# Centring x and W2 ahead of the first layer norm, splitting messages in PSUM, and zeroing two sums in one pass of 512-byte pieces

## The diff under test

A table row becomes four parts of 64 floats: source sums, destination sums, x + b2, and x + b2 less its mean over the features. Both sums are zeroed at the start by four DMAs of 512-byte pieces, and no scatter begins before all four have landed; the steps with a shared sum are gone. In the first stage VectorE also sums x + b2 per node and scales the sum, and ScalarE makes the centred copy with eight activations a step; the store of x then writes 512-byte pieces. W2 is centred once, so that the MLP's output plus the centred x has a mean of zero, and the two reductions and two subtractions per step ahead of the first layer norm's squares are gone. Gathers and node loads read rows of 1,024 instead of 768 bytes. The message and the rest of its split stay in the PSUM bank that held the projections. The core of the diff:

```diff
-    ROW = 3 * F
+    ROW = 4 * F
...
-        return table[0:P * COLS, :].rearrange("(p j) w -> p j w", p=P)[:, bass.ds(k * J, J), F:2 * F]
+        return table[0:P * COLS, :].rearrange("(p j) w -> p j w", p=P)[:, bass.ds(k * J, J), 2 * F:4 * F]
...
-            def clear_sums(part, first, runs, zeroed):
-                place = table.rearrange("(p r) w -> p r w", p=P)[:, bass.ds(first, runs), part * F:(part + 1) * F]
-                sp.dma_start(place, zeros[:, 0:F].unsqueeze(1).to_broadcast([P, runs, F])).then_inc(zeroed, 16)
+            def clear_sums(quarter):
+                place = table.rearrange("(p r) w -> p r w", p=P)[:, quarter * RP // 4:(quarter + 1) * RP // 4, 0:2 * F]
+                sp.dma_start(place, zeros[:, 0:2 * F].unsqueeze(1).to_broadcast([P, RP // 4, 2 * F])).then_inc(
+                    S["sums_zeroed"], 16)
...
-            clear_sums(0, 0, RP // 2, S["as_zeroed"])
+            clear_sums(0)
+            clear_sums(1)
...
-            clear_sums(0, RP // 2, RP // 2, S["as_zeroed"])
+            clear_sums(2)
+            clear_sums(3)
             load_x(0, 0)
-            sp.dma_start(table[N:NT, :].rearrange("(p r) w -> p r w", p=32)[:, :, F:2 * F],
-                         zeros[0:32, 0:F].unsqueeze(1).to_broadcast([32, (NT - N) // 32, F])).then_inc(S["ad_zeroed"], 16)
-            sp.wait_ge(S["as_zeroed"], 32)
+            sp.dma_start(table[N:NT, :].rearrange("(p r) w -> p r w", p=32)[:, :, 2 * F:4 * F],
+                         zeros[0:32, 0:2 * F].unsqueeze(1).to_broadcast([32, (NT - N) // 32, 2 * F])).then_inc(S["spare_zeroed"], 16)
+            sp.wait_ge(S["sums_zeroed"], 16 * 4)
 
             def sums_step(i, off):
                 load_attr(i, off + 2)
                 load_x(i, off + 1)
-                store_x(i, off - 1)
+                store_x(i, off - 2)
                 store_same(i, off - 1)
 
-            def shared_step(i, off):
-                k, s = at(i, off)
-                sums_step(i, off)
-                reuse(sp, chain[1]["scatter"], 16 * G * k)
-                clear_sums(2, 2 * ZR * k, ZR, S["ad_zeroed"])
-
-                sp.wait_ge(chain[0]["scatter"], 16 * G * k + 16 * G)
-                clear_sums(2, 2 * ZR * k + ZR, ZR, S["ad_zeroed"])
-
             for n in range(4):
-                shared_step(0, n)
-            with sp.Fori(1, SHARED // 4) as i:
-                for n in range(4):
-                    shared_step(i, n)
-            clear_acc(0)
-            with sp.Fori(SHARED // 4, SB // 4 - 1) as i:
-                clear_acc(i - SHARED // 4 + 1)
+                sums_step(0, n)
...
+            with sp.Fori(1, PIECES) as i:
+                clear_acc(i - 1)
                 for n in range(4):
                     sums_step(i, n)
             clear_acc(PIECES - 1)
-            for k in range(SB // 4 * 4 - 4, SB + 2):
+            for k in range(4 * PIECES, SB + 3):
...
-            def shared_step(i, off):
-                k, s = at(i, off)
-                reuse(pool, chain[1]["scatter"], 16 * G * k)
-                scatter(0, sums, 0, i, off)
-
-                pool.wait_ge(chain[0]["scatter"], 16 * G * k + 16 * G)
-                scatter(1, sums, 1, i, off)
-
-            pool.wait_ge(S["as_zeroed"], 32)
+            pool.wait_ge(S["sums_zeroed"], 16 * 4)
             for n in range(4):
-                shared_step(0, n)
-            with pool.Fori(1, SHARED // 4) as i:
-                for n in range(4):
-                    shared_step(i, n)
-            pool.wait_ge(chain[1]["scatter"], 16 * G * SHARED)
-            pool.wait_ge(S["ad_zeroed"], 16 * (2 * SHARED + 1))
-            with pool.Fori(SHARED // 4, SB // 4) as i:
+                sums_step(0, n)
+            with pool.Fori(1, SB // 4) as i:
...
+            def centre_x(i, off):
+                k, s = at(i, off)
+                n = rows(k)
+                act.wait_ge(S["x_mean"], k + 1)
+                for j in range(J):
+                    last = nc.scalar.activation(x_b[s][0:n, (2 * j + 1) * F:(2 * j + 2) * F],
+                                                x_b[s][0:n, 2 * j * F:(2 * j + 1) * F], ACT.Identity,
+                                                bias=mean_x[s][0:n, j:j + 1])
+                last.then_inc(S["x_dev"], 1)
...
-                act.wait_ge(S[pre + "dev"], k + 1)
+                act.wait_ge(S["res"], quad_of(k, 0) + (1 if pre == "e_" else 3))
...
-                                               rows_in[0:n, c * ROW:c * ROW + 2 * F], ident[0:n, 0:n])
+                                               rows_in[0:n, c * ROW + F:c * ROW + 3 * F], ident[0:n, 0:n])
...
-                    last = nc.tensor.matmul(y_ps[v][0:n, c * F:(c + 1) * F], hT[q][:, c * n:(c + 1) * n], w2[:, :],
+                    last = nc.tensor.matmul(y_ps[v][0:n, c * F:(c + 1) * F], hT[q][:, c * n:(c + 1) * n], w2c[:, :],
...
-                reuse(pe, S["msg"], k)
+                reuse(pe, S["msg_split"], k)
...
+            nc.vector.tensor_reduce(total_w[:, :], w2[:, :], AX_X, ALU.add).then_inc(S["w2_tot"], 1)
+            dve.wait_ge(S["w2_tot"], 1)
+            nc.vector.scalar_tensor_tensor(out=w2c[:, :], in0=total_w[:, 0:1].to_broadcast([HID, F]), scalar=-1.0 / F,
+                                           in1=w2[:, :], op0=ALU.mult, op1=ALU.add).then_inc(S["weights_made"], 1)
...
-            def split(name, value, i, off):
-                k, s = at(i, off)
-                w = tiles(k) * F
-                high, mid, low = (parts[s][:, part, 0:w] for part in range(3))
-                nc.vector.tensor_copy(high, value[:, 0:w]).then_inc(S[name + "_high"], 1)
+            def split(name, value, rest, i, off):
+                k, s = at(i, off)
+                t = tiles(k)
+                value, rest = value[:, 0:t, :], rest[:, 0:t, :]
+                high, mid, low = (v3(parts[s][:, part, 0:t * F]) for part in range(3))
+                nc.vector.tensor_copy(high, value).then_inc(S[name + "_high"], 1)
                 dve.wait_ge(S[name + "_high"], k + 1)
-                nc.vector.tensor_tensor(left[:, 0:w], value[:, 0:w], high, ALU.subtract).then_inc(S[name + "_left"], 1)
+                nc.vector.tensor_tensor(rest, value, high, ALU.subtract).then_inc(S[name + "_left"], 1)
                 dve.wait_ge(S[name + "_left"], k + 1)
-                nc.vector.tensor_copy(mid, left[:, 0:w]).then_inc(S[name + "_mid"], 1)
+                nc.vector.tensor_copy(mid, rest).then_inc(S[name + "_mid"], 1)
                 dve.wait_ge(S[name + "_mid"], k + 1)
-                nc.vector.tensor_tensor(low, left[:, 0:w], mid, ALU.subtract).then_inc(S[name + "_split"], 1)
-
-            def sums_step(i, off, part):
+                nc.vector.tensor_tensor(low, rest, mid, ALU.subtract).then_inc(S[name + "_split"], 1)
...
+                x_row = v3(x_b[s][0:n, :], 2 * F)[:, :, 0:F]
+                nc.vector.tensor_tensor(x_row, v3(x_in[s][0:n, :]), b2r[0:n, :].unsqueeze(1).to_broadcast([n, J, F]),
                                         ALU.add).then_inc(S["x_made"], 1)
-
-            dve.wait_ge(S["consts"], 16 * 6)
+                dve.wait_ge(S["x_made"], k + 1)
+                nc.vector.tensor_reduce(total_x[s][0:n, :], x_row, AX_X, ALU.add).then_inc(S["x_tot"], 1)
+                dve.wait_ge(S["x_tot"], k + 1)
+                reuse(dve, S["x_dev"], k - 1)
+                nc.vector.tensor_scalar(out=mean_x[s][0:n, :], in0=total_x[s][0:n, :], scalar1=-1.0 / F, scalar2=None,
+                                        op0=ALU.mult).then_inc(S["x_mean"], 1)
...
-                nc.vector.tensor_tensor(v[:, :, 0:F], v[:, :, 0:F], v[:, :, 2 * F:3 * F],
+                nc.vector.tensor_tensor(v[:, :, F:2 * F], v[:, :, 0:F], v[:, :, F:2 * F],
...
-                                        v3(tile[0:n, 0:c * ROW], ROW)[:, :, F:2 * F], ALU.add).then_inc(S["res"], 1)
+                                        v3(tile[0:n, 0:c * ROW], ROW)[:, :, 3 * F:4 * F], ALU.add).then_inc(S["res"], 1)
...
-            def deviate(pre, i, off):
-                k = at(i, off)[0]
-                if not exists(k):
-                    return
-                n, c = size(pre, k)
-                dve.wait_ge(S["res"], quad_of(k, 0) + (1 if pre == "e_" else 3))
-                nc.vector.tensor_reduce(total[pre][0:n, 0:c], v3(res[pre][0:n, 0:c * F]), AX_X,
-                                        ALU.add).then_inc(S[pre + "tot"], 1)
-                dve.wait_ge(S[pre + "tot"], k + 1)
-                nc.vector.scalar_tensor_tensor(out=v3(dev[pre][0:n, 0:c * F]),
-                                               in0=total[pre][0:n, 0:c].unsqueeze(2).to_broadcast([n, c, F]),
-                                               scalar=-1.0 / F, in1=v3(res[pre][0:n, 0:c * F]), op0=ALU.mult,
-                                               op1=ALU.add).then_inc(S[pre + "dev"], 1)
...
-                nc.vector.tensor_tensor(msg[:, 0:t * F].rearrange("p (g h f) -> p g h f", g=t, f=FH),
```

(117 more changed lines are left out.)

## The computation

```python
edge_index = jnp.stack([src, dst])
# layer 0: edge features are summed at both ends of each edge, then an MLP of width 128
agg = jnp.zeros((100000, 64)).at[src].add(edge_attr).at[dst].add(edge_attr)
y = jax.nn.relu(jnp.concatenate([x, agg], axis=1) @ W1 + b1) @ W2 + b2
x = layernorm(x + y)          # over the 64 features, eps 1e-5, no scale or shift
# layer 1: messages from dst, weighted, summed at src
q, k, v = (jnp.einsum('nhf,hfg->nhg', x.reshape(n, 4, 16), W) for W in (Wq, Wk, Wv))
alpha = (q[dst] * k[dst]).sum(-1) / 4 * (edge_weight * edge_weight_n2)[:, None]
out = segment_sum(alpha[:, :, None] * v[dst], src, n).reshape(n, 64)
x = layernorm(x + out)
```

## Where the time went without the edit

| what | before |
|---|---|
| median of three runs | 3277.89 us |
| profiled execution: own time, span | 3272.91 us, 3271.2 us |
| GpSimd busy (POOL) | 2533.9 us, 77% |
| VectorE busy (DVE) | 1830.6 us, 56% |
| TensorE busy (PE) | 1579.7 us, 48% |
| ScalarE busy (ACT) | 749.9 us, 23% |
| first table scatter, last table scatter start | 129.8 us, 1684.9 us |
| GpSimd in 700 to 1400 us: busy in 371 scatters, idle between | 587.5 us, 113.1 us |
| GpSimd gathers, second stage: busy, idle before them | 397.2 us, 134.6 us |
| two table-zeroing DMAs at the start | 12,672 KB each, 61.7 us to land |

### Its profile

How to read it: one execution, slowest core, us unless ns; L and a number is a source line. 1 busy time by engine, 2 the same in 40 slices (tenths; PEclk the granted TensorE clock), 3 DMA queues, 4 the chain that set the end, 5 groups by cost and what they waited for, 6 DMA issues and landing times. The chain is left out here.

```text
span 3271.2 us, 48803 instructions
## 1 busy us (share of the span) xinstructions
PE 1579.7 (48%) x14858; PEld 1251.4 (38%) x14858; DVE 1830.6 (56%) x5119; ACT 749.9 (23%) x1866; POOL 2533.9 (77%) x1673
## 2 busy tenths in 40 slices
PE   1122243333333333333218888878887888883000
PEld 0122232333333333333216666566665666652000
DVE  1233354444444444444417766777676776675998
ACT  0000000000000000000014444444444444442222
POOL 0255688888888888888876888888888888886998
PEclk9555555555555555555559888888888888886555
DMA  9988865555555556556444555555555555563687
GB/s 208 197 164 162 194 120 107 94 102 106 104 92 108 102 92 119 92 98 112 71 98 120 122 123 122 125 146 141 142 141 145 151 141 143 141 152 84 227 301 258
DMA packets 607214, 446.95 MB, mean 137 GB/s; under 512 B 494722, under 2 KB 514402, under 8 KB 607178
## 3 DMA queue, kind: packets, MB, share of 16 engines
q1 hardware_dynamic: 411304, 343.85, 35.4%
q0 software_dynamic: 187664, 76.94, 23.5%
q10 hardware_dynamic: 8210, 25.75, 1.9%
HBM read 229.34 MB, written 217.04 MB: 136 GB/s over the span
## 5 line engine op out<-in xcount | busy, mean ns | idle before, releaser
L438 POOL DMA_INDIRECT table<-pays,targets x391 | 629.0, 1609 | 301.3 <-DMA table<-zeros 127.4
L438 POOL DMA_INDIRECT acc<-pays,targets x391 | 649.8, 1662 | 135.5 <-issue 123.5
L438 POOL DMA_INDIRECT table<-payd,targetd x391 | 607.5, 1554 | 146.3 <-issue 117.7
L475 POOL DMA_INDIRECT edge_rows<-table,gidx x391 | 397.2, 1016 | 134.6 <-issue 113.1
L748 PE MATMUL pair<-parts,sames 128*128 128x64 bf16 x5856 | 272.0, 216 | 354.0 <-issue 237.7
L748 PEld LDWEIGHTS pair<-parts,sames 128*128 128x128 bf16 x5856 | 247.2, 113 | 401.9 <-issue 390.3
L748 PE MATMUL pair<-parts,samed 128*128 128x64 bf16 x2928 | 172.9, 241 | 433.1 <-DVE samed L930 433.1
L803 PE MATMUL pair<-xaT,w 128*128 128x512 f32 x588 | 364.1, 705 | 0.0
L814 PE MATMUL pair<-w,hT 128*128 128x64 f32 x2350 | 338.8, 294 | 0.0
L814 PEld LDWEIGHTS pair<-w,hT 128*128 128x128 f32 x2350 | 333.0, 218 | 1.6
L748 PEld LDWEIGHTS pair<-parts,samed 128*128 128x128 bf16 x2928 | 157.5, 130 | 448.3 <-DVE samed L930 448.3
(11 more groups left out here) (108 smaller groups left out, 3120.2 us busy)
## 6 DMA issues: line engine op xcount, KB each, us to landing
node_rows<-table SPq DMA_DIRECT2D x97, 768.0 KB
same_kept<-sames SPq DMA_DIRECT2D x97, 320.0 KB, 3.9
sames<-same_kept SPq DMA_DIRECT2D x97, 320.0 KB, 3.2
table<-zeros SPq DMA_DIRECT2D x2, 12672.0 KB, 61.7
table<-zeros SPq DMA_DIRECT2D x24, 1056.0 KB
acc<-zeros SPq DMA_DIRECT2D x22, 1152.0 KB, 6.3
node_out<-in_x SPq DMA_DIRECT2D x97, 256.0 KB, 3.0
table<-node_out SPq DMA_DIRECT2D x97, 256.0 KB, 3.7
```

The costliest lines, as they stand in the source:

```text
L438: nc.gpsimd.indirect_dma_start(dest[:, :], bass.IndirectOffsetOnAxis(ap=target[c][off % 4][:, g:g + 1], axis=0), pay[c][off % 4][:, g * F: ...
L475: nc.gpsimd.indirect_dma_start(xg[off % 4][0:n, g * ROW:(g + 1) * ROW], None, table[:, :], bass.IndirectOffsetOnAxis(ap=gidx[off % 4][0:n, ...
```

## A guess before measuring

The prediction took GpSimd to set the pace of the first two stages. From 3278 us it took 79 for chain waits, added 27 for zeroing and took 15 for second-stage scatters: 3211 us, range 3178 to 3250 us.

## On the chip

The kernel now needs 1.3% less time.

The changed kernel takes 3234.86 us (four runs, 3233.64 to 3240.87) against 3279.02 us before (four runs, 3276.12 to 3281.12), 44 us less. The ratio over all these runs is 0.9872, with a 95% interval of 0.9858 to 0.9886; the two medians alone give 0.9865. The profiled execution took 3234.15 us with a span of 3232.3 us; before it was 3272.91 us and 3271.2 us.

A forecast was written before the change was run, and what follows sets the result against it.

The forecast's parts named there:

- GpSimd bounds the first two stages: First two stages: GpSimd sets the pace; second-stage scatters and gathers with their gaps nearly fill the stage.
- the reductions and subtractions taken from VectorE are off the path: Second stage: VectorE waits 344 us for gathers, so removing these operations was claimed to save nothing directly.
- The waits between the chains: First stage: each chain's waits for the other's scatters, 50.6 + 28.2 = 79 us, go away with the shared sum.
- The zeroing, put at 27 us: Start: zeroing both sums at 348 GB/s takes 149 us; first scatter near 155 us, 27 us later.
- The second stage, put at 15 us: Second stage: scatters take 1662 against 1554 ns, in total 42 us; a third of it, 15 us, is saved.
- A third of the scatters' loss: Second stage: estimated part of the scatters' 42 us that goes, as the node sums' addition stays and other operations go.
- VectorE holds up GpSimd where its two inputs lie in SBUF: Second stage: VectorE operations with two SBUF inputs were assumed to delay scatters, 1662 ns against 1554 ns.
- larger rows cost nothing: Larger table rows were claimed to cost nothing while the DMA engines are half idle.
- The strongest way to the other side: Start: 512-byte pieces stay at 218 GB/s, zeroing ends near 238 us, 110 us later; slower by over 0.2%: chance 0.08.
- The sum for this way: Whole kernel, if zeroing stays at 218 GB/s: 3278 - 79 + 110 = 3309 us.

## Review

### Why the direction and the range held, and two of the four terms did not

The main cause of the 44 us is that GpSimd, whose descriptor writing sets the pace of the first two stages, lost less time in both. In the first stage the two scatter chains no longer wait for each other (-78 us), against a longer zeroing ahead of the first scatter (+60 us). In the second its indirect DMAs are held up less often by VectorE (about -26 us). With the joint zeroing alone in the kernel before, the time was 3261.1 us, 19 us less than before; the rest of the change brought it to 3234.9 us.

- That GpSimd bounds the first two stages: right. That the reductions and subtractions taken from VectorE are off the path: only half right. VectorE's wait for gathers grew from 344 to 519 us, so the work saved became idle time; but with the same work put back the kernel took 3248.8 us, 14 us more, as it changes which of GpSimd's DMAs meet VectorE.
- The waits between the chains, put at 79 us: right, and closer than its working. The first stage, from first scatter to first gather, became 77.7 us shorter. The 79 us counted 7 us of ordinary gaps (24 times 0.30 us) that stay; two more waits of the shared steps, 10 us beyond such gaps, went too, and the scatters into the table got 4.5 us longer in all.
- The zeroing, put at 27 us: wrong, it cost 59.5 us. The step that failed is the rate. The prediction took 348 GB/s from the last stage, which moves long pieces, and used it for 512-byte ones. They moved at 290 GB/s, so 51.9 MB need 179 us and not 149. A smaller slip: the 127.4 us that it took for the time at which the old zeroing ends is the length of GpSimd's wait, and the first scatter started at 129.8 us. With the same sums zeroed in 256-byte pieces the rate was 218 GB/s and the kernel took 3298.1 us; with whole rows zeroed in 2304-byte pieces the rate was 392 GB/s. The Trainium skill, in "DMA: Bandwidth & Descriptors", section Specifications, gives 512 bytes as the least transfer for full rate; here 512 bytes reached 74% of what 2304 bytes did, and the measurement decides.
- The second stage, put at 15 us: too small. It was 21 us between the two traces, and the rest of the change was worth 26 us on top of the zeroing. The kind of cause was named rightly, operations with two SBUF inputs beside the start of an indirect DMA, but the step from it to the saving failed. A third of the scatters' loss was to go with the operations that go; yet of 85 scatters over 1.7 us between 1760 and 2900 us before, 80 began inside the addition of the node sums, which stays. And only the scatters were counted. Gathers gained as much.
- What the runs showed of the second stage instead: with the split of the messages back in SBUF gathers took 1013 ns in place of 988 ns, and the kernel 3257.0 us. With the mean's reductions and subtractions put back, scatters took 1662 ns in place of 1631 ns, and the kernel 3248.8 us. These subtractions are hardly ever what holds a scatter up (6 of 76 long ones begin inside one); with them gone the addition of the node sums falls on the start of a scatter in 48 cases and not in 66. The saving there is one of timing, for which the prediction had no step; that its 15 us came near the 12 us by which the scatters' busy time fell is luck.
- That VectorE holds up GpSimd where its two inputs lie in SBUF: right, and shown. The Trainium skill states the rule in "SBUF — State Buffer", section Who interferes with whom: a VectorE instruction with two SBUF inputs contends with a GpSimd instruction that reads SBUF. The traces agree: with the node sums' addition moved away from the scatter's start, scatters fell to 1576 ns. The Trainium skill infers in the same section that a `tensor_tensor` of VectorE leaves the writing of DMA descriptors alone; here gathers that began inside a subtraction of two SBUF tiles took up to 1.25 us, and at most 1.01 us inside one with an input in PSUM, and the measurement decides.
- That larger rows cost nothing: no run isolates it. With rows of 1024 bytes the second stage still became shorter.
- The strongest way to the other side, zeroing no faster than 218 GB/s, did not come about with 512-byte pieces. With 256-byte ones it did, and that kernel, at 3298.1 us, is slower than the one before. The sum for this way, 3309 us, leaves out the second stage's saving, and its end of the zeroing, near 238 us, leaves out what comes ahead of it and between; the first scatter started at 249.1 us.

The terms as measured: -78 + 60 - 21 = -39 us between the two spans, against a forecast of -67 us. The two errors partly cancelled, 33 us too little for the zeroing and 6 us too little for the second stage, which is luck, and the range of 3178 to 3250 us was wide enough for the rest.

### What to carry to other kernels

Take a transfer rate from rows with the same piece length, or work out the fixed cost of a piece from two lengths. A rate of long pieces is too high for short ones. Where GpSimd's indirect DMAs set the pace, look in the timeline for what VectorE runs at the moment when one starts: an addition of two SBUF tiles there cost GpSimd up to half a microsecond here, and moving one input to PSUM took the cost away. Moving such an operation within the step only helps if it meets nothing else there.

### What the runs showed of the hardware

- A piece of a zeroing DMA took 9.4 ns and 0.0367 ns a byte on each of 16 DMA engines: one line through 218, 290 and 392 GB/s at 256, 512 and 2304 bytes. The DMA share read 0.95 to 1.03 in all three, so the share alone does not tell whether an engine moves many bytes or many pieces.
- Casts from float to bf16 that read SBUF (0.28 to 0.31 us against 0.41 to 0.42 us from PSUM) hardly held up GpSimd: with the split in SBUF 2 of 52 lengthened gathers started inside one, while 31 started inside one of the two subtractions with two SBUF inputs.
- The start of an indirect DMA is the sensitive moment: in the changed kernel, between 1760 and 2900 us, 68 scatters that started inside the node sums' addition took 2.02 us in the median, and 30 into which the addition came 0.4 us or more after their start took at most 1.61 us.
- Less work on VectorE changed GpSimd's time by 14 us with hardly one of the operations themselves in its way: the loads of node rows were issued 1.4 us earlier, and gathers landed late in the steps in which such a load came ahead of their landing.
